# Order of loads and one-hot tables in the routing part of a one-core top-2 mixture-of-experts kernel

## Chip, cores and metric

One core of one Trainium2 chip. The metric is the device time of one execution in microseconds (us); lower is better. The kernel before has a median of 542.73 us over three runs (542.2 to 542.79).

## The reference

`x` is 4096 tokens (64 x 64) of 256 features, `cond_256` one vector of 64 for each row of 64 tokens. Each token goes to 2 of 8 experts, each a three-layer network 256 to 512 to 512 to 256, and the weighted sum goes through a quantized linear layer.

```python
var = mean(x * x, axis=-1); xn = rms_w * (x * rsqrt(var + EPS))
gate = xn @ wg_W + wg_b + (cond @ gg_W + gg_b)
gate_w = softmax(gate); topk_w, topk_i = top_k(gate_w, 2)
h1 = relu(x @ W1[e] + b1[e]); h2 = relu(h1 @ W2[e] + b2[e]); out_e = h2 @ W3[e] + b3[e]
y = sum over the two chosen e of topk_w * out_e
q_weight = sign(weight) * (abs(weight) > 0.5 * w_scale)        # w_scale = mean |weight|
q_input = clip(round(y / i_scale), -128, 127)                  # i_scale = max |y| / 127
out = x + q_input @ q_weight.T * w_scale * i_scale + bias
```

## The kernel before

The five engines run their own instruction streams (`block.sync`, `gpsimd`, `scalar`, `vector`, `tensor`) that meet at semaphores. There are three parts.

*Routing, to about 60 us.* SyncE (SP) loads the transposed x in 8 groups of 512 tokens (`x_feat`, L346). For each group ScalarE squares it (L549), VectorE adds and splits the sums (L745, L753), ScalarE rounds them (L556), TensorE computes the gates (`gates_by_expert` L1050, `sums_by_expert` L1056 and L1057) and, after ScalarE's copy (`copy_gates`, L563), turns them by token (`gates_by_token`, L1064). The weights of an expert are 4096 words per partition, in EC = 4 chunks of 1024: rounding a chunk is L542 on ScalarE, its rest L691 on VectorE. Those of expert 0 come in one 2 MB DMA after all x groups (L350), and ScalarE rounds chunk g - 5 after group g's work, for g = 5 to 8. VectorE then picks the two experts of each token (L775 to L800), counts the tiles of each expert and gives every pair a slot (L807 to L832).

A table by slot is built with matmuls of one-hot factors, in four quarters n. `rows_of(n)` (L856, the slot's row in its tile) and `tiles_of(n)` (L850, L853, the slot's tile) run on VectorE; for n = 2 and 3 the row factor is made by ScalarE instead (L583, L587, semaphore `rows_high`). The first two tiles' rows have tables of their own (`first_tables`, L1092), read by `first_rows` (L866 to L868), which starts the first indirect gather (L454) of 256 token rows out of x. `tables(n)` (L1102) is the whole table; `all_rows` (L886 to L889) turns it into indices to gather by, `results_rows` (L893 to L896) into indices to scatter by. `pace_of_tiles` (L875 to L880) computes tile_e and how far the weights must be by each tile.

*Tiles, about 60 to 495 us.* 35 tiles of 256 slots, sorted by expert. The turn of tile i on TensorE: layer 1 of tile i, the transposes of the rows of tile i + 1 (`transpose_rows`, L1147, waits for the gather), layer 3 of tile i - 1 (`results`, L1162 to L1164), layer 2 of tile i (L1135, L1136, L1139, as layer 1). ScalarE adds the bias (L602) and rounds (L605), VectorE makes the rest (L920) and the split features (`features`, L934, L936). GpSimd gathers the rows of tile i + 2 once those of tile i + 1 are transposed (`gather`, L479, L483), adds the output's bias to x rows (L505) and scatters the results of tile i - 1 (L499). SP loads the following experts.

*Output, about 485 to 539 us.* The pair rows come back, are weighted, quantized and multiplied.

SP's order around the change: packed values, x groups, expert 0, then, once the gates are turned, the SBUF copy of expert 0's split weights to the other side (L357, 4 MB), at once the 8 loads of token rows `x_tok` (L359, 512 KB each, needed as the residual), the signal that the copy is there, and then, after `put_ready` (L896) and the gathers of two tiles, expert 1. `keep_busy(n)` issues n fp32 matmuls of 128 x 128 that nobody reads (L1034).

## Time and profile before

| | us |
|---|---|
| median of three runs | 542.73 |
| the profiled execution, its time | 541.4 |
| the profiled execution, its span | 539.3 |
| TensorE (PE) busy | 482.7 |
| VectorE (DVE) busy | 312.4 |
| ScalarE (ACT) busy | 311.9 |
| GpSimd (POOL) busy | 207.3 |

The span runs from the first to the last instruction of the profiled execution; 2.1 us lie around it. From 100 to 400 us TensorE is busy 99% of the time, so the tiles set that stretch; in the first 60 us it is busy for 40. The granted clock is TensorE's, as a share of full speed: 1.00 is 2.4 GHz, 0.50 is 1.2 GHz.

### The profile page before, as it was taken

The page shows a single profiled execution, that of the slowest core. Times are in us where ns is not written, and L with a number is a line of the kernel's source. Part 1 is how long each engine was busy: PE and PEld are TensorE (multiplying, and loading weights), DVE is VectorE, ACT ScalarE, POOL GpSimd, SP SyncE. Part 2 cuts the span into 40 slices and gives each one's busy share as a digit, 9 for nine tenths or more (in the row PEclk, how much of TensorE's full clock was granted, in tenths as well). Part 3 has the DMA queues.
Part 4 walks back from the last instruction along what each step waited for, and adds up shares of the span by engine and source line. Part 5 has one row for each costly group of instructions (what it writes and reads, how often), then busy time and mean ns, then how long its engine had stood idle before and what let it go on. Part 6 is the DMA issues. An engine that isn't in the chain of part 4 may idle for free.

```text
span 539.3 us, 13019 instructions
## 1 busy us (share of the span) xinstructions
PE 482.7 (90%) x3905; PEld 457.0 (85%) x3906; DVE 312.4 (58%) x486; ACT 311.9 (58%) x595; POOL 207.3 (38%) x351
## 2 busy tenths in 40 slices
PE   7928599999999999999999999999999999984354
PEld 2218499999999999999999999999999999983343
DVE  3698655466437744764377443853774763434866
ACT  5734664575458744854577446844874764457444
POOL 5000434545334445444344454543444543431300
PEclk9967599999999999999999999999999999996659
DMA  7569518115111231151112311151111147543208
GB/s 276 226 243 315 184 40 333 54 45 204 47 40 39 83 151 53 44 194 58 39 39 78 156 54 43 49 204 39 39 39 39 55 141 244 145 118 97 78 24 289
DMA packets 27872, 62.55 MB, mean 116 GB/s; under 512 B 3024, under 2 KB 19920, under 8 KB 26576
## 3 DMA queue, kind: packets, MB, share of 16 engines
q1 hardware_dynamic: 20384, 42.03, 21.9%
q0 software_dynamic: 6912, 18.88, 11.1%
q10 hardware_dynamic: 560, 1.44, 0.7%
q8 instruction: 8, 0.13, 0.1%
q14 instruction: 8, 0.07, 0.0%
HBM read 44.78 MB, written 13.37 MB: 108 GB/s over the span
## 4 chain that ended last, share of the span: by engine, by line
PE 79%; DVE 7%; DMA 6%; ACT 3%; issue 2%; SPq 1%; POOLq 1%; POOL 0%; DVEq 0%; ACTq 0%
PE bank L1135 19%; PE bank L1136 18%; PE bank L1139 18%; PE bank L1162 7%; PE bank L1163 6%; PE bank L1164 6%; DMA stage<-in_w 3%; PE bank L1147 3%; DMA rows<-in_x,take_row 1%; DMA stage<-pair_rows 1%; DVE room L1018 1%; POOLq L53 1%; SPq L346 1%; PE bank L1222 1%; ACT stage L651 1%
## 5 line engine op out<-in xcount | busy, mean ns | idle before, releaser
L602 ACT ACTIVATE bank<-bank,packed_sb 128x256 f32<-128x256 f32 x280 | 113.0, 443 | 146.2 <-PE bank L1139 129.3
L1135 PE MATMUL bank<-h1T_rounded,ring 128*128 128x256 f32 x560 | 139.1, 282 | 1.1 <-DVE h1T_rest L920 1.1
L1136 PE MATMUL bank<-h1T_rounded,ring 128*128 128x256 f32 x560 | 139.0, 281 | 0.0
L920 DVE TENSOR_TENSOR h2T_rest<-bank,h2T_rounded 128x512 fp32r<-128x512 f32 x70 | 46.9, 687 | 104.1 <-ACT h2T_rounded L605 104.1
L1135 PEld LDWEIGHTS bank<-h1T_rounded,ring 128*128 128x128 f32 x560 | 105.5, 188 | 1.5 <-issue 1.5
L1136 PEld LDWEIGHTS bank<-h1T_rounded,ring 128*128 128x128 f32 x560 | 105.4, 188 | 0.0
L499 POOL DMA_INDIRECT pair_rows<-y_both,put_now x70 | 75.9, 1084 | 57.5 <-DVE y_both L945 31.5
L1139 PE MATMUL bank<-h1T_rest,ring 128*128 128x256 f32 x560 | 89.2, 281 | 0.0
L1162 PE MATMUL bank<-ring,h2T_rounded 128*128 128x256 f32 (+1 forms) x280 | 83.0, 296 | 6.6 <-issue 6.6
L483 POOL DMA_INDIRECT rows<-in_x,take_now x72 | 71.3, 990 | 41.2 <-POOL take_now L479 30.2
L691 DVE TENSOR_TENSOR ring<-stage,ring (+1 forms) x60 | 69.6, 1220 | 21.8 <-ACT ring L542 21.8
L1163 PE MATMUL bank<-ring,h2T_rounded 128*128 128x256 f32 (+1 forms) x280 | 79.9, 285 | 0.0
L1164 PE MATMUL bank<-ring,h2T_rest 128*128 128x256 f32 (+1 forms) x280 | 79.8, 285 | 0.0
L920 DVE TENSOR_TENSOR h1T_rest<-bank,h1T_rounded 128x512 fp32r<-128x512 f32 x70 | 48.2, 690 | 49.3 <-ACT h1T_rounded L605 49.3
L1139 PEld LDWEIGHTS bank<-h1T_rest,ring 128*128 128x128 f32 x560 | 76.2, 188 | 0.0
L1135 PE MATMUL bank<-xt_rounded,ring 128*128 128x256 f32 x280 | 73.9, 285 | 1.6 <-DVE xt_rest L936 1.6
L542 ACT ACTIVATE ring<-stage (+1 forms) x60 | 58.9, 1047 | 27.7 <-issue 25.3
L1136 PE MATMUL bank<-xt_rounded,ring 128*128 128x256 f32 x280 | 73.6, 285 | 0.0
L479 POOL COPY take_now<-take_row 128x1 int32 (+1 forms) x72 | 10.9, 182 | 147.5 <-PE bank L1147 140.7
L1162 PEld LDWEIGHTS bank<-ring,h2T_rounded 128*128 128x128 f32 x280 | 53.8, 192 | 8.6 <-issue 8.3
L1139 PE MATMUL bank<-xt_rest,ring 128*128 128x256 f32 x280 | 56.6, 284 | 0.0
L1135 PEld LDWEIGHTS bank<-xt_rounded,ring 128*128 128x128 f32 x280 | 53.5, 191 | 2.2 <-issue 2.2
(211 smaller groups left out, 702.3 us busy)
## 6 DMA issues: line engine op xcount, KB each, us to landing
stage<-in_w SPq DMA_DIRECT2D x8, 2048.0 KB, 7.4
slot<-in_xT SPq DMA_DIRECT2D x8, 512.0 KB, 9.2
ring<-ring SPq DMA_DIRECT2D x1, 4096.0 KB, 17.6
room<-in_x SPq DMA_DIRECT2D x8, 512.0 KB, 10.8
room<-pair_rows SPq DMA_DIRECT2D x4, 1024.0 KB, 5.6
stage<-pair_rows SPq DMA_DIRECT2D x4, 1024.0 KB, 5.5
out<-room SPq DMA_DIRECT2D x8, 512.0 KB, 3.6
rows<-in_x,take_now POOLq DMA_INDIRECT x72
```

Source lines behind the costliest of these rows:

```text
L483: nc.gpsimd.indirect_dma_start(rows[h][:, :], None, x, bass.IndirectOffsetOnAxis(ap=take_now[h][:, 0:1].bitcast(U32), axis=0)).then_inc(ga ...
L499: nc.gpsimd.indirect_dma_start(pair_rows, bass.IndirectOffsetOnAxis(ap=put_now[h][:, 0:1].bitcast(U32), axis=0), y[h][:, :], None).then_in ...
L542: nc.scalar.activation(ring[:, bass.ds(side * SLOT + piece % EC * (2 * CH), CH)], raw_chunk(piece), ACT.Copy).then_inc(chunks_rounded, 1)
L602: last = nc.scalar.activation(part, part, ACT.Relu, bias=bias[:, bass.ds(e * MK + (2 * b + m), 1)])
L691: V.tensor_tensor(ring[:, bass.ds(at + CH, CH)], raw_chunk(piece), ring[:, bass.ds(at, CH)].bitcast(F32), ALU.subtract).then_inc(chunks_do ...
L920: V.tensor_tensor(dst[1][:, col], psum[b][:, :], dst[0][:, col].bitcast(F32), ALU.subtract).then_inc(ready, 1)
L1135: PE.matmul(dst, rounded, part, start=(k == 0), stop=False)
L1136: PE.matmul(dst, rest, part, start=False, stop=False)
L1139: last = PE.matmul(dst, rounded, src[1][:, k * TW:(k + 1) * TW], start=False, stop=(k == chunks - 1))
L1162: PE.matmul(dst, part[0], rounded, start=(k == 0), stop=False)
L1163: PE.matmul(dst, part[0], rest, start=False, stop=False)
L1164: last = PE.matmul(dst, part[1], rounded, start=False, stop=(k == MK - 1))
```

## The change

SP loads expert 0 as four pieces of 512 KB, one behind each of x groups 4 to 7, each with a semaphore of its own for which ScalarE waits before it rounds that chunk. The signals for expert 0's weights come after the copy to the other side. The 8 loads of token rows are issued only when the gathered rows of tiles 0 and 1 have landed (each `gathered` at 32), each with its own semaphore; GpSimd waits for the first before it adds the bias for tile 0, and for the other seven after the scatter of tile 0. VectorE makes `tiles_of(1)` straight after `first_rows`, puts `pace_of_tiles` and the two comparisons for is_first and is_second into the turn of tile 0, behind `all_rows`, and makes the row factor of the last quarter itself (`rows_of(3)`), where ScalarE made it. TensorE gets dummy matmuls in three places (6 before the gates, 5 and 6 around `tables(1)`), and waits for `extra_ready` after the transposes of tile 0, no longer before them.

```diff
--- before.py
+++ after.py
@@ -234,12 +234,13 @@
         ffn_in = sem("ffn_in")
         bias_in = sem("bias_in")
         feat_in = [sem(f"feat_in{n}") for n in range(NX)]
-        tok_in = sem("tok_in")
+        tok_in = [sem(f"tok_in{n}") for n in range(NX)]
         squares_done, squares_added = sem("squares_done"), sem("squares_added")
         sums_rounded, sums_ready = sem("sums_rounded"), sem("sums_ready")
         gateT_done, gateT_copied, gateT_turned = sem("gateT_done"), sem("gateT_copied"), sem("gateT_turned")
         first_ready, first_done = sem("first_ready"), sem("first_done")
         side_copied = sem("side_copied")
+        piece_in = [sem(f"piece_in{n}") for n in range(EC)]
         expert_in = [sem(f"expert_in{n}") for n in range(2)]
         slots_ready = sem("slots_ready")
         in_tile_ready, tokens_ready = sem("in_tile_ready"), sem("tokens_ready")
@@ -345,25 +346,26 @@
             for g in range(NX):
                 sp.dma_start(x_feat[:, :, g * TG:(g + 1) * TG],
                              xT[:, g * TG:(g + 1) * TG].rearrange("(k p) t -> p k t", p=P)).then_inc(feat_in[g], 16)
+                if g >= NX - EC:
+                    piece = g - (NX - EC)
+                    sp.dma_start(raw_chunk(piece), w[:, piece * CH:(piece + 1) * CH]).then_inc(piece_in[piece], 16)
 
             def load_expert(e, slot):
                 sp.dma_start(stage[:, slot * WE:(slot + 1) * WE], w[:, bass.ds(e * WE, WE)]).then_inc(expert_in[slot], 16)
 
-            load_expert(0, 0)
-            sp.wait_ge(expert_in[0], 16)
-            sp.sem_inc(raw_ready, FILL)
             sp.wait_ge(gateT_turned, NX)
             sp.wait_ge(chunks_done, EC)
             sp.dma_start(ring[:, SLOT:2 * SLOT].bitcast(F32), ring[:, 0:SLOT].bitcast(F32)).then_inc(side_copied, 16)
+            sp.wait_ge(side_copied, 16)
+            sp.sem_inc(raw_ready, FILL)
+            sp.sem_inc(chunks_rounded, EC)
+            sp.sem_inc(chunks_done, EC)
+            for h in range(2):
+                sp.wait_ge(gathered[h], 32)
             for g in range(NX):
                 sp.dma_start(x_tok[:, g * GC * H:(g + 1) * GC * H].rearrange("p (c h) -> p c h", c=GC),
-                             x[g * TG:(g + 1) * TG, :].rearrange("(c p) h -> p c h", p=P)).then_inc(tok_in, 16)
-            sp.wait_ge(side_copied, 16)
-            sp.sem_inc(chunks_rounded, EC)
-            sp.sem_inc(chunks_done, EC)
+                             x[g * TG:(g + 1) * TG, :].rearrange("(c p) h -> p c h", p=P)).then_inc(tok_in[g], 16)
             sp.wait_ge(put_ready, 1)
-            for h in range(2):
-                sp.wait_ge(gathered[h], 32)
             load_expert(1, 1)
             sp.wait_ge(expert_in[1], 16)
             sp.sem_inc(raw_ready, FILL)
@@ -371,7 +373,7 @@
                 for slot in range(2):
                     sp.wait_ge(chunks_done, turn * 2 * FILL + (slot - 1) * FILL)
                     load_expert(2 * turn + slot, slot)
-                    sp.wait_ge(expert_in[slot], 16 * turn + 16)
+                    sp.wait_ge(expert_in[slot], 16 * turn + 16 * slot)
                     sp.sem_inc(raw_ready, FILL)
 
             def wait_scatters(col):
@@ -510,15 +512,19 @@
                 if isinstance(tile, int) and n == 0:
                     pool.wait_ge(take_ready, 1)
                     pool.wait_ge(ffn_in, 32)
-                    pool.wait_ge(tok_in, 16 * NX)
                 if not last:
                     gather(tile, n + 2)
+                if isinstance(tile, int) and n == 0:
+                    pool.wait_ge(tok_in[0], 16)
                 if n < FULL:
                     add_bias(tile, n)
                 if isinstance(tile, int) and n == 1:
                     pool.wait_ge(put_ready, 1)
                 if later(tile, n, 1):
                     scatter(tile, n - 1)
+                if isinstance(tile, int) and n == 1:
+                    for g in range(1, NX):
+                        pool.wait_ge(tok_in[g], 16)
 
             turns(pool, turn)
 
@@ -570,7 +576,7 @@
                 if g >= 2:
                     copy_gates(g - 2)
                 if 5 <= g < 5 + EC:
-                    act.wait_ge(raw_ready, EC)
+                    act.wait_ge(piece_in[g - 5], 16)
                     round_chunk(g - 5, 0)
 
             act.dma_start(b3_b[:, :], b3.rearrange("e m -> (e m)").partition_broadcast(P)).then_inc(bias_in, 16)
@@ -578,14 +584,13 @@
             act.wait_ge(mean_ready, 1)
             nc.scalar.activation(root[:, :], mean_sq[:, :], ACT.Sqrt).then_inc(root_ready, 1)
             act.wait_ge(slots_ready, 1)
-            for n in range(2, 4):
-                for c in range(HC):
-                    last = nc.scalar.activation(onehot_r[n][:, c // 2, :, c % 2], each_r[:, :, 0], ACT.Square, scale=-1.0,
-                                                bias=slot_high[:, (n - 2) * HC + c:(n - 2) * HC + c + 1])
-                last.then_inc(distances, 1)
-                act.wait_ge(distances, n - 1)
-                nc.scalar.activation(onehot_r[n], onehot_r[n], ACT.Relu, scale=-1.0, bias=one_e[:, 0:1]
-                                     ).then_inc(rows_high, 1)
+            for c in range(HC):
+                last = nc.scalar.activation(onehot_r[2][:, c // 2, :, c % 2], each_r[:, :, 0], ACT.Square, scale=-1.0,
+                                            bias=slot_high[:, c:c + 1])
+            last.then_inc(distances, 1)
+            act.wait_ge(distances, 1)
+            nc.scalar.activation(onehot_r[2], onehot_r[2], ACT.Relu, scale=-1.0, bias=one_e[:, 0:1]
+                                 ).then_inc(rows_high, 1)
 
             def expert(tile, n):
                 if isinstance(tile, int) and n < 2:
@@ -953,6 +958,9 @@
                     features(tile, n + 1)
                 if isinstance(tile, int) and n == 0:
                     all_rows()
+                    pace_of_tiles()
+                    V.tensor_tensor(by_ce(is_first[:, :]), e_of, over_e(which[:, 0, :]), ALU.is_equal)
+                    step(V.tensor_tensor(by_ce(is_second[:, :]), e_of, over_e(which[:, 1, :]), ALU.is_equal))
                 if later(tile, n, 1):
                     results(tile, n - 1)
                 if not last:
@@ -965,15 +973,13 @@
                     weights_of_pairs(2 * n)
                     weights_of_pairs(2 * n + 1)
 
-            pace_of_tiles()
+            tiles_of(1)
             V.tensor_tensor(by_ce(prob[:, :]), by_ce(prob[:, :]), over_e(top[:, :]), ALU.subtract
                             ).then_inc(logits_ready, 1)
-            V.tensor_tensor(by_ce(is_first[:, :]), e_of, over_e(which[:, 0, :]), ALU.is_equal)
-            step(V.tensor_tensor(by_ce(is_second[:, :]), e_of, over_e(which[:, 1, :]), ALU.is_equal))
-            tiles_of(1)
+            tiles_of(2)
             features(0, 0)
-            tiles_of(2)
             tiles_of(3)
+            rows_of(3)
             dve.wait_ge(extra_ready, 1)
             turns(dve, turn)
 
@@ -1040,6 +1046,7 @@
             keep_busy(3)
             pe.wait_ge(packed_in, 16)
             PE.matmul(p_small[0:NB, 0:E], condT_sb[:, :], gg_sb[:, :], start=True, stop=True).then_inc(cond_done, 1)
+            keep_busy(6)
             pe.wait_ge(wgf_ready, 1)
 
             def gates_by_expert(g):
@@ -1096,8 +1103,10 @@
 
             def tables(n):
                 pe.wait_ge(tokens_ready, n + 1)
-                if n >= 2:
-                    pe.wait_ge(rows_high, n - 1)
+                if n == 2:
+                    pe.wait_ge(rows_high, 1)
+                elif n == 3:
+                    pe.wait_ge(rows_ready, 3)
                 for c in range(HC):
                     last = PE.matmul(p_table[n // 2][:, 0:NU], onehot_r[n][:, c // 2, :, c % 2],
                                      onehot_t[n][:, c // 2, :, c % 2],
@@ -1108,7 +1117,9 @@
             first_tables(0)
             first_tables(1)
             tables(0)
+            keep_busy(5)
             tables(1)
+            keep_busy(6)
 
             def weights(side, first, k, width, col, cols):
 
@@ -1122,8 +1133,6 @@
                 else:
                     filled = pe.value_load(table[0:1, bass.ds(tile + n, 1)], min_val=EC - less, max_val=FILL * E - less)
                     pe.wait_ge(chunks_done, filled)
-
-            pe.wait_ge(extra_ready, 1)
 
             def layer(psum, side, first, chunks, src, done):
 
@@ -1184,6 +1193,7 @@
                     layer(p_l2, n % 2, W2O // CH, MK, h1T, l2_done)
 
             transpose_rows(0, 0)
+            pe.wait_ge(extra_ready, 1)
             turns(pe, turn)
```

## Rows read from the trace of the kernel before

**Rows 1.** TensorE's waits, 75 to 480 us (us in total, times, longest).
```profile
PE bank L1135 <- DVE h1T_rest L920: 0.5, 1, 0.5
```

**Rows 2.** The chain that ended last, in order of time (start, us, what).
```profile
6.07 16.05 DMA stage<-in_w
...
54.48 5.83 DMA rows<-in_x,take_row
60.35 0.70 PE bank L1147 x2
```

**Rows 3.** Timeline of ScalarE, 20 to 32 us (start, us, instruction, idle before and its releaser).
```profile
22.18 1.06 ACT L542 ACTIVATE ring<-stage 128x1024 fp32r<-128x1024 f32 x1 [2.45 <-SPq L354]
...
30.98 0.59 ACT L563 ACTIVATE room<-bank 9x512 f32<-9x512 f32 x1
```

**Rows 4.** Timeline of TensorE, 9 to 25 us.
```profile
10.31 0.40 PE L1056 MATMUL bank<-h1T_rounded,ninth 128*9 128x512 f32 x1
...
22.72 1.88 PE L1050 MATMUL bank<-slot,gate_in 128*9 128x512 f32 x4
```

**Rows 5.** Timeline of VectorE, 32 to 58 us.
```profile
32.45 0.18 DVE L775 TENSOR_SCALAR small<-bank 128x32 f32<-128x32 f32 x1
...
49.27 1.22 DVE L856 TENSOR_TENSOR room<-small,stage 128x2048 f16<-128x2048 f16 x1
...
51.32 0.89 DVE L853 TENSOR_TENSOR room<-room,stage 128x1408 f16<-128x1408 f16 x1
...
52.52 0.17 DVE L868 TENSOR_SCALAR take_row<-stage 128x4 int32<-128x4 f32 x1
...
54.86 0.41 DVE L971 TENSOR_TENSOR is_first_sb<-y_both,which 128x256 f32<-128x256 f32 x1
```

**Rows 6.** Timeline of TensorE, 41 to 63 us.
```profile
41.27 9.02 PE L1034 MATMUL bank<-ident 128*128 128x128 f32 x60
...
52.27 1.09 PE L1102 MATMUL bank<-room 128*128 128x88 f16 x16 [1.09 <-DVE room L853]
57.52 1.35 PE L1102 MATMUL bank<-room 128*128 128x88 f16 x16 [4.15 <-DVE room L853]
...
62.64 0.55 PE L1135 MATMUL bank<-xt_rounded,ring 128*128 128x256 f32 x1 [1.60 <-DVE xt_rest L936]
```

**Rows 7.** Timeline of TensorE, 67 to 79 us.
```profile
69.69 0.36 PE L1135 MATMUL bank<-h1T_rounded,ring 128*128 128x256 f32 x1 [0.58 <-DVE h1T_rest L920]
...
78.31 0.60 PE L1147 MATMUL bank<-ident,rows 128*128 128x128 f32 x4
```

**Rows 8.** Windows of the trace: engines' busy us, then TensorE's granted clock, DMA share, GB/s.
```profile
52.00:53.00 1.00, 0.73 (x14) 0.73 (x15) 0.93 (x5) 0.97 (x2) 0.01 (x1) 0.81 0.95 308
...
62.60:66.30 3.70, 3.66 (x17) 3.69 (x18) 3.27 (x4) 0.72 (x2) 2.15 (x2) 0.50 0.23 71
```

**Rows 9.** Timeline of GpSimd, 54 to 82 us.
```profile
54.48 0.95 POOL L454 DMA_INDIRECT rows<-in_x,take_row  x1 [0.31 <-issue]
...
74.28 0.94 POOL L483 DMA_INDIRECT rows<-in_x,take_now  x1 [0.30 <-issue]
...
80.09 1.11 POOL L483 DMA_INDIRECT rows<-in_x,take_now  x1 [0.81 <-POOL take_now L479]
```

**Rows 10.** DMA queues, 54.2 to 56.0 us: packets, MB, share of 16 engines.
```profile
q1 hardware_dynamic: 667, 0.66, 109.6%
```

**Rows 11.** DMA queues, 73.9 to 77.5 us.
```profile
q0 software_dynamic: 96, 0.26, 24.7%
```

**Rows 12.** DMA queues, 78.8 to 84.5 us, the queues that moved anything.
```profile
q1 hardware_dynamic: 111, 1.82, 85.0%
q14 instruction: 1, 0.01, 0.3%
```

**Rows 13.** Timeline of VectorE, 71 to 75 us.
```profile
71.62 0.20 DVE L889 TENSOR_SCALAR take_row<-stage 128x84 int32<-128x84 f32 x1
74.28 0.69 DVE L920 TENSOR_TENSOR h2T_rest<-bank,h2T_rounded 128x512 fp32r<-128x512 f32 x1 [2.45 <-ACT h2T_rounded L605]
```

## The prediction

> **What bounds the kernel now.** I read the waits of TensorE first, then the chain of work that ended last, then the timelines of single engines from 5 to 85 us, then windows for the clock and the DMA queues. From 75 to 480 us TensorE waits for another engine only once, for 0.5 us [rows 1]: the tiles are bound by TensorE's own work, and the change touches nothing of a later tile. So what it is worth is how much earlier TensorE starts on the tiles, less what it then waits for in the first two. Every number below is a shift against the trace of before.
>
> Ahead of the tiles the chain has two long DMA pieces [rows 2]: expert 0's weights from 6.07 to 22.12, and the second half of the first gather, issued at 54.48 and landed at 60.31. The reader should see that neither is slow by itself. The weights queue behind all x groups, and the gather shares the engines with the token rows.
>
> **Part 1, weights in pieces.** ScalarE sits idle for 2.45 us until the 2 MB are there, rounds the first chunk at 22.18 and has no gap worth naming until its last copy at 30.98 [rows 3]. The transfer ended at 22.12 with everything behind it, so pieces in turn with x groups 4 to 7 end at about the same time; piece 0 is then there some 8 us earlier (three groups and three pieces of 0.5 MB follow it, and the 2 MB of weights at the end took about 6 us of the 16), and x group 7 comes some 5 us later than now, near 20 us, for a use at 23.6. ScalarE could go on at 19.73, 2.45 us earlier. TensorE can't follow all of it. It starts gates group 6 at 22.72 [rows 4]; a group costs 1.88 for the gates, some 0.56 for the sums and 0.34 for the turning, so group 7's gates start at 25.5, its last sums at 28.2 after a second round of sums and turning (0.9), done at 28.75. ScalarE's copy of group 6 waits for sums done at 27.85, then come the last chunk (1.04, to 29.45) and the last copy, at 29.5 against 30.98. VectorE splits the last chunk from 29.5 to 30.7 (1.22 us) where it now ends at 32.45 [rows 5]. Gain 1.8 us. Bounds: 1.0, if group 6 or 7 of x lands a microsecond late, to 2.45.
>
> The six dummy matmuls ahead of the gates: 60 instructions, that is 30 such matmuls, took 9.02 us [rows 6], 0.30 each as a mean over both clock levels, so 1.8 us here. They begin at 3.6 and end by 5.4 to 6.2, where the first gates start at 5.36. Cover: the first sums start at 10.31 on VectorE's word [rows 4], and the gates of groups 0 and 1 are done by about 9.8. Nothing; without those 0.5 us of cover it would be the delay of the first gates, up to 0.8 us.
>
> **Part 2, the gather and what stands behind it.** VectorE's work from 32.45 to `first_rows` is unchanged, so take_row, written at 52.52 [rows 5], comes at 50.7. GpSimd's second instruction ended at 55.43 and the rows landed 4.9 us later [rows 2, 9]. While it waited, the hardware queue of the token rows had all the engines: 109.6% of them and no packet of the gather's queue from 54.2 to 56.0 [rows 10]. With nothing else running, the gather of tile 2 (instruction ends at 75.22) has its packets between 74.6 and about 76.8 [rows 9, 11], 1.6 to 2.2 us after the instruction. So the first rows would land at 53.6 plus 2 = 55.6 instead of 60.31, 4.7 us earlier.
>
> TensorE isn't ready for them that early. `tables(0)` at 50.5 and 1.1 us long, five dummies (1.5 us; 2.1 at the low clock), `tables(1)`, whose operand VectorE now has at 52.7 instead of 57.5 (the pace tables and comparisons, 52.6 to 55.3, no longer stand before it, and tiles_of is 2 times 0.89 [rows 5]), 1.35 us as now [rows 6], then six dummies, 1.8 us. That is 56.5, and with 0.7 us for the transposes 57.2, where they now end at 61.05 [rows 2]. Shift 3.85 us, bounds 3.0 (all eleven dummies at the low clock) to 4.4. GpSimd has written `extra` at 58.46 minus 1.8 = 56.7, so the wait that is moved behind the transposes costs nothing; before the move it would have cost 0.2. Behind it stand only the turns of TensorE.
>
> VectorE does features of tile 0 next, and is free: tiles_of(1), the subtraction and tiles_of(2) end by 54.9. Then tiles_of(3) and rows_of(3), 1.8 + 1.22 [rows 5], end 3 us after the features, when ScalarE has just rounded the first half of h1. ScalarE loses its second set of one-hots (7 us, which would have ended at 59.2 in the new time, before its first work on tile 0 at about 60); nothing is gained here by that alone. Layer 1 of tile 0 starts at 58.8 and, at the same clock, lasts as long.
>
> **The clock in tile 0.** Now layer 1 of tile 0 runs at 0.50 up to 66.3 [rows 8], 3.7 us of it, for a cost of 1.8 us against the full clock. The clock had fallen at 52.6 (0.81 in that window [rows 8]) behind 1.09 us of idleness [rows 6] and a run of tiny matmuls. The dummies fill the time from 51.5 to 56.5, so it may well be back at 1.00 by then, but 1.6 us of waiting for the features stand between the transposes and layer 1 [rows 6]. I expect it low again in or before layer 1, so shift stays 3.85; the other end is 5.6.
>
> **The pace tables in turn 0.** 2.7 us (52.6 to 55.3 [rows 5]) go behind `all_rows`, which ends at 71.82. VectorE was idle for 2.45 us before its next work at 74.28 [rows 13]. It is late by 0.2 us there; nobody waits for that half before layer 3, and `paced` is up 3 us before turn 1. Nothing.
>
> **Part 3, the token rows where they go to.** SP now issues them when tile 1's rows have landed, about 62.9. They are 4.2 MB; at the some 350 GB/s of [rows 10] (0.66 MB in 1.8 us) they run from 63.5 to 75.5. In that stretch falls the gather of tile 2. Now it ends its second instruction 5.5 us after layer 2 of tile 0 starts (75.22 against 69.69 [rows 7, 9]) and TensorE takes its rows at 78.31, 8.6 after that start, without a wait. With landing near 76.8 there are 1.5 us to spare. Under the token rows the landing takes 4.9 us instead of some 1.6: 3.3 more, less 1.5, a wait of 1.8 us. Layer 2 of tile 1 now waits 0.5 us for VectorE [rows 1], which comes out of it. Net 1.3 us lost; bounds 0, if the gather gets its share at once, and 4. On GpSimd, adding the bias, the scatter of tile 0 and the gather of tile 3 are behind the new waits, but the first token rows land by 66 and the last by 76, before the scatter. On SP expert 1 now queues behind them and lands near 82.5, where it now lands at 86.7; its first chunk is rounded at 106. Nothing.
>
> A second row says how a gather fares: the one at 80.09 [rows 9], issued while expert 1's 2 MB ran, had no packet until 84.5; the hardware queue alone moved data [rows 12]. The Trainium skill, "DMA: Bandwidth & Descriptors", section on queues, rings and completion order, says that each DMA engine takes turns between its queues, packet by packet. By that rule the gather's 0.26 MB would take twice their time, under 1 us more, inside the 1.5 us that are spare, and the sum would be 1.3 us better. Here the rows disagree with it.
>
> **The sum.** 3.85 - 1.3 = 2.55 us off the profiled execution's 541.4, so 538.9. Its span is 539.3. The median of the runs shown is 1.3 above the profiled one, and the shift applies to it as well: 542.73 - 2.5 = 540.2.
>
> **Rivals.**
> (A) *The clock falls in the new wait.* A wait of 1.8 us in TensorE's stream is longer than the 1.09 us before the fall at 52.6. At half speed for 3.7 us, as in tile 0 [rows 8], it costs 1.8 more: 3.85 - 1.3 - 1.8 = 0.75, 542.0. For it: the fall at 52.6. Against it: that one had small matmuls around it, this one has dense layers on both sides and two transposes within it.
> (B) *The gather isn't held up,* or hides in the spare 1.5 us: shift 3.85 to 5.6, 538.9 to 537.1. For it: from 56.0 on both queues' packets moved side by side, and the rows that TensorE needs are only 0.26 MB [rows 11]. Against it: [rows 10, 12]. This is also what the Trainium skill's rule on turns between queues (same page and section) would make of it.
> (C) *Slower.* As [rows 12] has it, the gather gets nothing until the hardware queue is empty. Then it starts at 75.5 and lands at 76.8 to 77.5, against a need at 74.4 (low clock in tile 0). A wait of 2.4 to 3.1, less 0.5, and 1.8 for the clock: 3.7 to 4.4, and with the early bound of the dummies (3.0) the sum is 0.7 to 1.4 slower, 543.4 to 544.1. It decides once the landing is more than 1.7 us behind TensorE's need and the dummies keep TensorE to 58. In [rows 9 to 11] the gather got packets from 56.0 on, with token rows still in flight, which speaks against a full block.
> (D) *Tile 0 runs at the full clock and nothing falls later:* 5.6 - 1.3 = 4.3, 538.4.
> (E) *The pieces do nothing,* because TensorE or a late x group takes all of it: 2.55 - 1.8 = 0.75, 542.0.
>
> **Chances.** Forecast (2 to 3.2 off) 0.38, A 0.24, B 0.18, C 0.07, D 0.08, E 0.05. A spreads by half a microsecond to both sides of 0.75, so a good third of it is over the 1.1 us (0.2%) that a measurement of this kernel can tell from no change; so 0.73 faster, 0.20 the same, 0.07 slower. The range leaves out C and the far end of B: 537.6 to 542.6.
>
> **What would show it.** ScalarE's idle 2.45 us ahead of the first chunk gone, and L775 at 30.6 on VectorE. The first gather landing about 2 us behind GpSimd, transposes of tile 0 ending near 57.2, layer 1 starting at 58.8. In the window of layer 1 of tile 0 the clock, 0.5 or 1.0. A wait of TensorE for the DMA of rows ahead of tile 2's transposes, about 1.8 us, near 74, with the token rows in flight, and the clock behind it. From 85 us on both timelines the same but for the shift. Wrong would be: no such wait, or a layer 2 of tile 0 that starts later than 66.

## The result and the profile after

| | before | after |
|---|---|---|
| median, us | 542.22 (540.72 to 542.79, 7 runs) | 537.14 (535.55 to 539.06, 7 runs) |
| profiled execution: time / span, us | 541.4 / 539.3 | 536.06 / 534.1 |
| mean granted clock of it | 0.944 | 0.962 |

The ratio is 0.9909, with a 95% interval of 0.9891 to 0.9928: 0.9% or about 5.1 us faster. Forecast were 540.2 and a range from 537.6; the sign was right, the gain was twice the forecast, and the median lies 0.5 us below the range.

The page first. The granted clock, by slices of 13.4 us; before, then after:

```profile
PEclk9967599999999999999999999999999999996659
```
```profile
PE 481.5 (90%) x3939; PEld 457.5 (86%) x3940; DVE 313.6 (59%) x487; ACT 305.1 (57%) x578; POOL 207.3 (39%) x351
...
PEclk9978999999999999999999999999999999997668
```

TensorE's busy time is what it was (482.7 before). What differs stands in the clock, in the third to fifth digit (27 to 67 us) and among the last four.

The chain of waits of after, from take_row to the rows of tile 2 (start, us, what):

```profile
50.98 0.18 DVE take_row L873
...
51.45 1.55 POOL rows L456
53.00 0.31 issue
53.30 3.35 DMA rows<-in_x,take_row
56.70 0.45 PE bank L1156 x2
...
68.95 5.79 DMA rows<-in_x,take_now
```

Of the two DMA pieces of [rows 2], the weights' 16 us are gone from the chain and the gather's 5.83 is 3.35. A new one of 5.79 stands in tile 1's turn. The engines one by one (start, us, instruction, idle before and its releaser): ScalarE where it waited in [rows 3], VectorE as in [rows 5, 13], GpSimd as in [rows 9].

```profile
19.39 0.59 ACT L569 ACTIVATE room<-bank 9x512 f32<-9x512 f32 x1 [0.97 <-PE bank L1064]
19.89 1.04 ACT L548 ACTIVATE ring<-stage 128x1024 fp32r<-128x1024 f32 x1
```
```profile
30.88 0.18 DVE L780 TENSOR_SCALAR small<-bank 128x32 f32<-128x32 f32 x1
...
51.05 0.88 DVE L855 TENSOR_TENSOR room<-small,stage 128x1408 f16<-128x1408 f16 x1
51.97 0.89 DVE L858 TENSOR_TENSOR room<-room,stage 128x1408 f16<-128x1408 f16 x1
52.78 0.42 DVE L977 TENSOR_TENSOR prob<-prob,small 128x256 f32<-128x256 f32 x1
53.12 0.88 DVE L855 TENSOR_TENSOR room<-small,stage 128x1408 f16<-128x1408 f16 x1
54.03 0.89 DVE L858 TENSOR_TENSOR room<-room,stage 128x1408 f16<-128x1408 f16 x1
...
68.92 0.69 DVE L925 TENSOR_TENSOR h2T_rest<-bank,h2T_rounded 128x512 fp32r<-128x512 f32 x1
```
```profile
51.45 1.55 POOL L456 DMA_INDIRECT rows<-in_x,take_row  x1 [41.84 <-DVE take_row L873]
53.30 1.52 POOL L456 DMA_INDIRECT rows<-in_x,take_row  x1 [0.31 <-issue]
...
68.95 0.94 POOL L485 DMA_INDIRECT rows<-in_x,take_now  x1 [0.30 <-issue]
```

ScalarE has its first chunk at 19.89 without the 2.45 us of waiting, and VectorE's split is done 1.57 us earlier (30.88 against 32.45). The `f16` rows are `tiles_of(1)` and `tiles_of(2)`, and beside them the first gather's two instructions take 1.55 and 1.52 us. Before, the second took 0.95 [rows 9] and the first 1.19:

```profile
52.99 1.19 POOL L454 DMA_INDIRECT rows<-in_x,take_row  x1 [43.38 <-DVE take_row L868]
```

L925 at 68.92 has no wait in front: VectorE comes to it from the pace tables, 4.75 us after layer 2 of tile 0 starts (4.59 before), and TensorE never waits for it.

TensorE, which answers to [rows 6, 7], and its windows, which answer to [rows 8] (busy us of PE, PEld, DVE, ACT, POOL, then granted clock, DMA share, GB/s):

```profile
51.38 1.35 PE L1040 MATMUL bank<-ident 128*128 128x128 f32 x10
52.92 0.82 PE L1111 MATMUL bank<-room 128*128 128x88 f16 x16 [0.19 <-DVE room L858]
53.58 1.57 PE L1040 MATMUL bank<-ident 128*128 128x128 f32 x12
54.98 0.38 PE L1156 MATMUL bank<-ident,rows 128*128 128x128 f32 x2
56.70 0.44 PE L1156 MATMUL bank<-ident,rows 128*128 128x128 f32 x2 [1.33 <-DMA rows<-in_x,take_row]
...
58.74 0.36 PE L1144 MATMUL bank<-xt_rounded,ring 128*128 128x256 f32 x1 [1.60 <-DVE xt_rest L941]
...
64.17 0.36 PE L1144 MATMUL bank<-h1T_rounded,ring 128*128 128x256 f32 x1 [0.58 <-DVE h1T_rest L925]
...
74.06 0.44 PE L1156 MATMUL bank<-ident,rows 128*128 128x128 f32 x2 [1.10 <-DMA rows<-in_x,take_now]
74.79 0.44 PE L1156 MATMUL bank<-ident,rows 128*128 128x128 f32 x2 [0.29 <-DMA rows<-in_x,take_now]
```
```profile
52.00:53.00 1.00, 0.81 (x9) 0.62 (x8) 1.00 (x2) 0.73 (x1) 1.00 (x1) 1.00 0.00 0
...
58.70:62.00 3.30, 3.26 (x32) 3.25 (x33) 2.73 (x4) 1.53 (x4) 2.15 (x2) 1.00 0.19 51
...
72.50:75.00 2.50, 1.11 (x9) 0.66 (x8) 2.29 (x8) 1.90 (x4) 0.00 (x0) 1.00 1.05 359
```

Layer 1 of tile 0 starts at 58.74 (forecast 58.8), but it now runs at 1.00 where it ran at 0.50: its way to layer 2 takes 5.43 us instead of 7.05. The clock rose at 43.3 and did not fall before 483.6. The wait ahead of tile 2's transposes is there, 1.4 us in two pieces. That gather's second instruction ends at 69.89. From 67 to 72 us the software queue q0, which carries the gathers, has no packet; the hardware queue q1, with the token rows, has the engines. The queue lines of 70 to 72 us:

```profile
q1 hardware_dynamic: 747, 0.74, 109.8%
```

From 72 to 74 us the gather's packets run, beside 473 of the token rows:

```profile
q0 software_dynamic: 91, 0.26, 37.3%
```

The rest of the difference is behind the tiles. Layer 3 of the last tile, before and after:

```profile
487.67:493.42 5.75, 5.45 (x24) 5.19 (x24) 0.00 (x0) 5.03 (x13) 0.00 (x0) 0.54 0.30 107
```
```profile
483.38:488.34 4.96, 4.66 (x24) 4.45 (x24) 0.00 (x0) 4.28 (x11) 0.00 (x0) 0.66 0.36 125
```

The shift of one trace against the other, milestone by milestone:

| milestone | before | after | earlier by |
|---|---|---|---|
| VectorE behind the weights | 32.45 | 30.88 | 1.57 |
| layer 1 of tile 0 | 62.64 | 58.74 | 3.90 |
| layer 2 of tile 0 | 69.69 | 64.17 | 5.52 |
| layer 2 of tile 1 | 82.26 | 77.92 | 4.34 |
| last layer 3 | 487.67 | 483.38 | 4.29 |
| its end (VectorE takes the result) | 493.42 | 488.34 | 5.08 |
| span | 539.3 | 534.1 | 5.2 |

### The profile page after: what moved, and what is told of

It is laid out like the page before. It is cut to its first block, busy times and chain, and to the rows that moved or that the text cites. A ratio compares the mean times of both kernels' runs of the same rounds, so it can differ in the third digit from the quotient of the medians.

```text
span 534.1 us, 13079 instructions
## 1 busy us (share of the span) xinstructions
PE 481.5 (90%) x3939; PEld 457.5 (86%) x3940; DVE 313.6 (59%) x487; ACT 305.1 (57%) x578; POOL 207.3 (39%) x351
## 4 chain that ended last, share of the span: by engine, by line
PE 80%; DVE 8%; DMA 5%; issue 2%; ACT 2%; POOLq 1%; POOL 1%; SPq 0%; DVEq 0%; ACTq 0%
PE bank L1144 18%; PE bank L1148 18%; PE bank L1145 18%; PE bank L1171 7%; PE bank L1172 6%; PE bank L1173 6%; PE bank L1156 3%; DVE room L1024 2%; DMA slot<-in_xT 2%; PE bank L1057 1%; DMA rows<-in_x,take_now 1%; DMA stage<-pair_rows 1%; POOLq L53 1%; DMA rows<-in_x,take_row 1%; ACT stage L656 1%
## 5 line engine op out<-in xcount | busy, mean ns | idle before, releaser
L925 DVE TENSOR_TENSOR h2T_rest<-bank,h2T_rounded 128x512 fp32r<-128x512 f32 x70 | 47.0, 689 | 102.8 <-ACT h2T_rounded L610 102.7
L925 DVE TENSOR_TENSOR h1T_rest<-bank,h1T_rounded 128x512 fp32r<-128x512 f32 x70 | 48.3, 691 | 48.2 <-ACT h1T_rounded L610 48.2
L1144 PE MATMUL bank<-xt_rounded,ring 128*128 128x256 f32 x280 | 72.9, 282 | 1.7 <-DVE xt_rest L941 1.6
L548 ACT ACTIVATE ring<-stage (+1 forms) x60 | 58.8, 1047 | 26.1 <-issue 26.1
L1145 PE MATMUL bank<-xt_rounded,ring 128*128 128x256 f32 x280 | 72.6, 282 | 0.0
```

The source lines that it names most:

```text
L548: nc.scalar.activation(ring[:, bass.ds(side * SLOT + piece % EC * (2 * CH), CH)], raw_chunk(piece), ACT.Copy).then_inc(chunks_rounded, 1)
L925: V.tensor_tensor(dst[1][:, col], psum[b][:, :], dst[0][:, col].bitcast(F32), ALU.subtract).then_inc(ready, 1)
L1144: PE.matmul(dst, rounded, part, start=(k == 0), stop=False)
L1145: PE.matmul(dst, rest, part, start=False, stop=False)
```

## The experiments

Each kernel was timed beside the kernel before on the same chip, and the ratios are to that. The medians of before beside them go from 541.58 to 543.95, so kernels are compared by ratio, or by medians where they ran on the same chip. "The token-row loads" are SP's 8 loads.

### Pieces alone, on the kernel before

```diff
+                if g >= NX - EC:
+                    sp.dma_start(raw_chunk(piece), w[:, piece * CH:(piece + 1) * CH]).then_inc(piece_in[piece], 16)
...
-            load_expert(0, 0)
...
-                    act.wait_ge(raw_ready, EC)
+                    act.wait_ge(piece_in[g - 5], 16)
```

> The kernel before with part 1 alone: expert 0's weights in four pieces between the x groups, all else as before. Theory (the gain is a sum of separate terms): VectorE's first instruction behind the chunks at 30.9 where before has 32.45, everything behind it 1.6 us earlier up to the output, tile 0 still at the low clock; 1.6 us faster than before. Rival (the pieces do nothing that lasts, since the first gather still lands with the end of the token rows): the token rows also start 1.6 earlier, but if their end is set by something else the shift is gone at the first tile: 0 to 0.5 us faster.

Measured: 540.44 us, ratio 0.9958 (0.9942 to 0.9975), 1.7 us by the medians. ScalarE's first chunk comes at 20.67 with no wait for it. VectorE is done at 31.66, 0.8 us later than in after, and the reason stands in TensorE's first gates. Here, and then in after, where six dummies run ahead of them:

```profile
5.41 6.37 PE L1052 MATMUL bank<-slot,gate_in 128*9 128x512 f32 x8 [1.81 <-DMA slot<-in_xT]
```
```profile
6.09 3.60 PE L1057 MATMUL bank<-slot,gate_in 128*9 128x512 f32 x8
```

The eight take 6.37 us instead of 3.60, so the first sums start at 11.71 instead of 9.91, and 0.8 us of that is still there at the gates of group 5 (20.41 against 19.63). Tile 0 is cold (clock down from 55.4 to 65.6).

By the medians the pieces alone are worth about what the working gave them. This trace, of the slowest of the four executions (541.61), doesn't show it as far as the tiles: the gather's second instruction starts 0.76 us earlier than before (53.72), but the rows land behind the token rows at 60.10, 0.2 earlier than before (60.31), and layer 1 of tile 0 starts at 62.44, 0.2 earlier. That is the rival of the expectation. What the faster executions did there, no trace shows.

### Token-row loads late alone, on the kernel before

```diff
-            for g in range(NX):
-                sp.dma_start(x_tok[...], x[...]).then_inc(tok_in, 16)
             sp.wait_ge(side_copied, 16)
...
-            sp.wait_ge(put_ready, 1)
             for h in range(2):
                 sp.wait_ge(gathered[h], 32)
+            for g in range(NX):
+                sp.dma_start(x_tok[...], x[...]).then_inc(tok_in[g], 16)
+            sp.wait_ge(put_ready, 1)
...
```

> The kernel before with only the token rows moved behind the gathers of tiles 0 and 1 (and GpSimd's waits for them). Theory: the first gather lands 3 us earlier, near 57, but TensorE can't use it, because tables(1) waits for VectorE until 57.5 and ends at 58.9; transposes of tile 0 end near 59.7 instead of 61.05, 1.3 us earlier; then TensorE waits some 1.4 us for the rows of tile 2, of which 0.5 was waiting before, so 0.9 is lost. Sum 0.4 us faster than before, the same within noise. Rival (moving the token rows is where the whole gain comes from): 3 us or more faster.

Measured: 542.74 us, ratio 1.0006 (0.9990 to 1.0022): no change. The trace has rival A in full. Layer 1 of tile 0 starts 1.2 us earlier (61.44), layer 2 only 0.4 (69.25, the clock is down to 66.9), then TensorE waits for tile 2's rows and the clock falls again:

```profile
79.93 1.02 PE L1151 MATMUL bank<-ident,rows 128*128 128x128 f32 x3 [1.90 <-DMA rows<-in_x,take_now]
```
```profile
80.60:83.90 3.30, 3.30 (x16) 3.30 (x17) 2.37 (x4) 0.00 (x0) 1.55 (x4) 0.50 1.08 445
```

By itself, this part gives back in tile 1 more than it gains in tile 0: layer 2 of tile 1 starts at 85.11, 2.9 us later than before. This execution (543.13) is one of the longer of its ten, which go from 541.01 to 543.84.

### The change without its dummy matmuls

```diff
-            keep_busy(6)
             pe.wait_ge(wgf_ready, 1)
...
             tables(0)
-            keep_busy(5)
             tables(1)
-            keep_busy(6)
```

> The changed kernel without its three new groups of dummy matmuls (6, 5 and 6). Theory (the dummies are what keeps the clock at 1.00 through tile 0): granted clock 0.50 in layer 1 of tile 0, layer 2 of tile 0 starts 1.6 us later than in the changed kernel, 1.6 us slower. Rival (luck of the clock's phase, dummies don't matter): tile 0 at 1.00 in some runs and at 0.50 in others in both kernels, no difference in the median beyond 0.5 us. Second rival (the dummies only delay the transposes): 0 to 1 us faster.

Measured: 541.58 us, ratio 0.9968 (0.9943 to 0.9993). That is 3.2 us less gain than after's ratio, twice what was expected for them. Layer 1 of tile 0 starts at 58.62, as with the dummies, so they neither delay nor speed the way there. But the clock is down from 53.3 to 63.6, and layer 2 starts at 66.25 instead of 64.17. Then the gather of tile 2 takes 5.6 us to land, and a second fall (77.2 to 80.6) comes with the wait for it:

```profile
77.60 1.16 PE L1153 MATMUL bank<-ident,rows 128*128 128x128 f32 x4 [2.58 <-DMA rows<-in_x,take_now]
```
```profile
58.60:62.60 4.00, 3.98 (x19) 4.00 (x20) 2.69 (x3) 1.02 (x3) 2.12 (x2) 0.50 0.25 70
78.00:80.50 2.50, 2.50 (x14) 2.44 (x13) 2.06 (x4) 0.00 (x0) 0.86 (x3) 0.50 0.99 420
```

2.1 us of the loss are tile 0's and 2.3 those of tile 1's turn (layer 2 of tile 1 starts at 82.34); the last layer 3 is 4.3 us later than in after. The trace is of one of the two longest of six executions (542.06); two others took 539.08 and 538.75 at a mean clock of 0.952 and 0.953 instead of 0.944, so not every execution has to lose all of this. The two parts alone add up to some 2 us (2.3 and -0.3 by their ratios), as this kernel has (1.7), and the whole change has 4.9 by its ratio: the missing 3 us come with the dummies.

### Only the first six dummies taken away

```diff
             PE.matmul(p_small[0:NB, 0:E], condT_sb[:, :], gg_sb[:, :], start=True, stop=True).then_inc(cond_done, 1)
-            keep_busy(6)
             pe.wait_ge(wgf_ready, 1)
```

> The changed kernel without the six dummies ahead of the gates; the eleven around tables(1) stay. Theory (the early six have cover and bring nothing): same start of the part behind the chunks (30.6 to 31.7, by the landing of the x groups), within 0.3 us of the changed kernel. Rival (they bring the gates of groups 0 and 1 to the full clock earlier): sums of group 0 up to 1 us later without them and 0.5 to 0.8 us slower.

Measured: 537.09 us beside 537.20 for the change on the same chip; ratio 0.9932 (0.9914 to 0.9951). Layer 1 of tile 0 starts at 58.31, its layer 2 at 63.75, the last layer 3 at 483.39, all as with them. The first eight gates take 5.44 us here, and the first sums start at 10.61 instead of 9.91; what is lost there is absorbed by waits for x (VectorE is done at 30.56, against 30.88). The trace without any dummies has VectorE done at 30.59, that of the pieces alone at 31.66. With the six it was 30.88 and 30.71 in the two traces of the change, and 31.66 in one where x group 1 landed late (last rows on ScalarE). So what the six are worth at the start, nothing or up to 0.8 us, is not shown. The loss of the kernel without any dummies belongs to the eleven around `tables(1)`.

### Token-row loads behind tile 2's gather

```diff
             for h in range(2):
-                sp.wait_ge(gathered[h], 32)
+                sp.wait_ge(gathered[h], 48)
```

> The changed kernel with the token rows issued when the rows of tile 2 have landed (SP waits for 48 instead of 32 on both semaphores). Theory (TensorE's waits of 1.1 + 0.3 us ahead of tile 2's transposes come from the token rows): those waits gone, rows landing near 71.5, layer 2 of tile 1 waits about 0.5 us for VectorE as in the kernel before; 0.9 us faster than the changed kernel. Expert 1 lands some 6 us later, near 89, before its first use at about 101, so nothing is lost. Rival (the indirect gather is slow by itself, whatever else runs): the same waits, no difference. Rival (the delay moves on): TensorE waits later for expert 1's weights or the rows of tile 3, as long or longer.

Measured: 538.31 us, ratio 0.9932 (0.9909 to 0.9956): no gain over the change. TensorE takes tile 2's rows at 73.93 without a wait, which shows that the loads were what held up the gather. But in this trace the clock is down from 58.1 to 61.5, layer 1 of tile 0 starts at 58.60 and layer 2 at 65.32, 6.72 us where after has 5.43; and the delay has moved. GpSimd comes to its next gather only after waiting for the token rows (SP issues them from 72.84 to 80.09, and expert 1 behind them), and TensorE's waits from 62 to 480 us name late rests of h2 (ahead of layer 3) and late weights instead:

```profile
90.04 0.31 POOL L481 COPY take_now<-take_row 128x1 int32 x2 [5.30 <-DMA room<-in_x]
```
```profile
PE bank L1171 <- DVE h2T_rest L925: 1.0, 1, 1.0
PE bank L1144 <- DVE ring L696: 0.8, 1, 0.8
```

The last layer 3 starts at 484.91, 1.5 us later than in after.

### Token-row loads back in their old place

```diff
             sp.dma_start(ring[:, SLOT:2 * SLOT].bitcast(F32), ring[:, 0:SLOT].bitcast(F32)).then_inc(side_copied, 16)
+            for g in range(NX):
+                sp.dma_start(x_tok[...], x[...]).then_inc(tok_in[g], 16)
             sp.wait_ge(side_copied, 16)
...
-            for g in range(NX):
-                sp.dma_start(x_tok[...], x[...]).then_inc(tok_in[g], 16)
```

> The changed kernel with the 8 token-row loads back in their old place, right behind the SBUF copy; all else as changed. Theory (the token rows hold up the first gather by some 3 us and the gather of tile 2 otherwise): rows of tile 0 land near 59.5 where the changed kernel has 56.7, TensorE idles for 4 us, the clock falls in it, layer 1 of tile 0 starts near 61.5 (58.7 in the changed kernel) at 0.50; no wait ahead of tile 2's transposes. Later by 2.8 + 1.7 less 0.9 to 1.1: 3.5 us slower than the changed kernel. Rival (dummies and VectorE's order do it, the token rows hardly matter): within 1 us of the changed kernel.

Measured: 543.11 us, ratio 0.9988 (0.9965 to 1.0011): 4.3 us of the change's gain lost by the ratios, 5.7 against the next kernel on the same chip, where 3.5 were expected. The rows of the first gather as they landed:

```profile
59.91 0.44 PE L1156 MATMUL bank<-ident,rows 128*128 128x128 f32 x2 [2.11 <-DMA rows<-in_x,take_row]
61.57 0.44 PE L1156 MATMUL bank<-ident,rows 128*128 128x128 f32 x2 [1.23 <-DMA rows<-in_x,take_row]
```

Layer 1 of tile 0 starts at 63.61. Against after's 58.74 that is 4.9 us, 1.4 of them older than the gather (x group 1 landed late in this trace, VectorE is done at 32.30) and 3.5 the gather's, where the expectation had 2.8. Then tile 0 is cold again (the clock is down from 62.6 to 69.5, behind the two waits for the rows that the dummies don't reach): layer 1 to layer 2 takes 7.81 us instead of 5.43, 2.4 more, where the expectation had 1.7. The wait at tile 2 is gone, which gives 1.2 back; the last layer 3 starts at 489.43.

### Last rows on ScalarE again

```diff
-            for c in range(HC):
+            for n in range(2, 4):
+                for c in range(HC):
...
             tiles_of(3)
-            rows_of(3)
...
+                if n >= 2:
+                    pe.wait_ge(rows_high, n - 1)
```

> The changed kernel with the last quarter's row factor made by ScalarE again. Theory (there was no gain in moving it by itself): ScalarE is done at 52.7 + 6.8 = 59.5, before its first work on tile 0 at 60.4, VectorE has 1.2 us less to do before the rest of h1 but waits for ScalarE there anyway; no difference, 0 to 0.3 us. Rival (ScalarE would be late for tile 0): first L607 of tile 0 later than 60.4 and layer 2 of tile 0 with it, 0.5 to 1.5 us slower.

Measured: 537.42 us, ratio 0.9877 (0.9842 to 0.9912). Tile 0 goes from layer 1 to layer 2 in 5.44 us (59.43 to 64.87), as after's 5.43; the waits at tile 2 are 1.1 and 0.5. No difference that these runs can tell: the last part of the change is worth nothing, as the working had it. The profiled execution is a long one all the same (539.59); where its time goes is in the part on what stays open.

### Token-row loads split, three early and five after tile 2's gather

```diff
+            for g in range(3):
+                sp.dma_start(x_tok[...], x[...]).then_inc(tok_in[g], 16)
             sp.wait_ge(side_copied, 16)
...
-                sp.wait_ge(gathered[h], 32)
-            for g in range(NX):
+                sp.wait_ge(gathered[h], 48)
+            for g in range(3, NX):
```

> The changed kernel with three of the eight token-row loads issued behind the SBUF copy and the other five once the rows of tile 2 have landed. The run with all eight after tile 2 lost its gain to GpSimd, which waited 5.3 us for the last token rows (to 90.0) and brought the scatter of tile 1's results, then VectorE and TensorE (0.8 + 1.0 us) late. Theory: with 2.6 MB instead of 4.2 the last token rows land near 81, before GpSimd asks for them at 86; the first gather isn't held up if the three loads are through by 51; no wait ahead of tile 2's transposes and no later one, 0.9 us faster than the changed kernel. Rival (the early three still collide with the first gather): its landing later than 57, layer 1 of tile 0 later than 59, as slow as the changed kernel or slower.

Measured: 536.85 us, ratio 0.9869 (0.9820 to 0.9919). Layer 2 of tile 0 starts when it did (64.23), and tile 1's turn has only its old half microsecond:

```profile
72.86 0.60 PE L1159 MATMUL bank<-ident,rows 128*128 128x128 f32 x4
...
76.81 0.36 PE L1147 MATMUL bank<-h1T_rounded,ring 128*128 128x256 f32 x1 [0.50 <-DVE h1T_rest L928]
```

Layer 2 of tile 1 starts 1.1 us earlier than in after, and the last layer 3 too (482.27). There the gain ends in this trace: the clock is down from 480.7 to 487.6, over all of that layer, and its end is at 488.03 against 488.34. That this execution took 538.28 us and after's 536.06 comes from behind it, from the output.

### The split, with more dummies ahead of tile 0 and in the last turn

The edit against the split:

```diff
                     transpose_rows(tile, n + 1)
+                if last:
+                    keep_busy(16, p_l1[0])
...
             transpose_rows(0, 0)
+            keep_busy(6, p_l1[1])
```

> The kernel of the split token rows with dummy matmuls in two more places: 6 between the transposes and layer 1 of tile 0 (into a bank that is free there), and 16 in the last turn ahead of the last layer 3, where TensorE idles for 4.0 us and then runs its last 24 matmuls at 0.50. Theory (what is left of the spread between executions is the clock in tile 0, and the last layer 3 costs up to 2.2 us too much): clock 1.00 through tile 0 in every run and in the last layer 3; the results of the last tile 0.8 to 2.2 us earlier than without the 16, and the slower cluster of times (near 539 in the changed kernel) gone: median 1 to 3 us under the changed kernel. Rival (the slower cluster has another cause): still two clusters, median within 1 us of the changed kernel.

Measured: 538.32 us, ratio 0.9899 (0.9848 to 0.9949): not better. The dummies do lift the clock over the last layer 3, but they can't start before TensorE comes out of 2.8 us in which it is given nothing, and end when the layer would be half done:

```profile
481.04 3.83 PE L1043 MATMUL bank<-ident 128*128 128x128 f32 x32 [2.81 <-issue]
484.62 0.36 PE L1174 MATMUL bank<-ring,h2T_rounded 128*128 x1
```
```profile
484.62:488.02 3.40, 3.09 (x27) 2.88 (x25) 0.00 (x1) 3.40 (x9) 0.00 (x0) 1.00 0.02 5
```

The layer starts at 484.62 and ends at 488.02 at full clock; in the kernel before this one it started at 482.27 and ended at 488.03 at half. What the dummies save they take.

### The changed kernel, the split and the split with six dummies, together

The changed kernel again, without an edit:

> The changed kernel itself once more, beside the variants on one chip and for a second trace. Theory (its two clusters of times, near 536 and near 539, differ by the clock in tile 0 or behind the wait for tile 2's rows): if this trace's execution is in the slower cluster, it shows a fall of the clock between 56 and 80 us that the first trace does not have, and tile 0 or the turn of tile 1 1.7 us longer. Rival (it is the start: the x groups land later in some executions): VectorE's first instruction behind the chunks up to 1.5 us later, clock as in the first trace.

Measured: 537.20 us, ratio 0.9920 (0.9904 to 0.9936). Its trace repeats the first: layer 1 at 58.47, layer 2 at 63.91, waits of 1.8 and 0.3 at tile 2, last layer 3 at 483.70, its end at 488.37, and no fall of the clock from 42.8 to 483.1.

The split again, as above:

> The kernel with three token-row loads early and five after tile 2's rows again, in more rounds. Theory: 0.9 to 1.4 us faster than the changed kernel (last layer 3 of the tiles started at 482.3 against 483.4 in the traces). Rival: no difference in the medians beyond 0.3 us, since the clock falls as often.

Measured: 536.35 us, ratio 0.9908 (0.9894 to 0.9921); layer 2 of tile 1 at 76.20, last layer 3 at 482.35, its end at 487.89. Better by 0.8 in the medians, with intervals that overlap.

The split with six dummies between the transposes and layer 1 of tile 0:

```diff
             transpose_rows(0, 0)
+            keep_busy(6, p_l1[1])
             pe.wait_ge(extra_ready, 1)
```

> The split token rows with 6 dummy matmuls between the transposes and layer 1 of tile 0 only; the 16 of the last turn are left out, since they started at 481.0 behind 2.8 us in which TensorE issued nothing, and ended 2.4 us after the last layer 3 could have begun. Theory: clock 1.00 from 44 us to the end of the tiles, the last layer 3 at 482 again; 0 to 1.5 us faster than the split alone, by how often that one's clock falls in tile 0. Rival (the clock in tile 0 isn't what spreads the times): the same as the split alone.

Measured: 536.21 us, ratio 0.9887 (0.9870 to 0.9904), the lowest of the three. It is faster than the kernel before, and by 1.0 us in the medians than the changed one, where the two intervals just touch; so that step is likely and not settled. Its profiled execution is the slowest of its five (538.28; the others 534.19 to 536.70), and the trace says what the split still risks. The gather of tile 3 is issued at 75.75, behind the five loads and expert 1's 2 MB, and lands 11.8 us later (chain, then TensorE):

```profile
75.75 11.79 DMA rows<-in_x,take_now
```
```profile
87.58 0.44 PE L1159 MATMUL bank<-ident,rows 128*128 128x128 f32 x2 [2.07 <-DMA rows<-in_x,take_now]
```

In the other three traces with this order of loads (the split twice, and the split with more dummies) the same rows are there when TensorE comes for them at 85.42, 84.81 and 85.12.

## Why the prediction was wrong by half, point by point

**The baseline.** 0.5 of the 3.1 us between 540.2 and 537.14 is the median of before, 542.73 over three runs and 542.22 over seven. The rest is the shift: 5.1 in the medians and 5.3 in the traces, forecast 2.5.

**Part 1, the pieces.** 1.8 forecast, 1.57 in the trace, 1.7 alone. ScalarE could start at 19.89 instead of the forecast 19.73, and the last split ends at 30.9. Right in the change, where the token rows are out of the way. The run of the pieces alone supports the price by its medians, but not by its trace: with the token rows in their old place only 0.2 us reached tile 0 there.

**Part 2, the shift of tile 0.** 3.85 forecast, 3.90 measured, from two terms that were each off by a microsecond; that they met again at 3.9 is luck. I had taken GpSimd's instructions from [rows 9] unchanged, but the edit puts `tiles_of(1)` beside them and they take 0.9 us more in all. The kernels with the old order of VectorE have 1.19 and 0.95 (token rows late alone), those with the new one 1.55 and 1.52, also where the token rows are back in their old place; so it is the order of VectorE and not the DMA traffic. The rows landed at 56.65 instead of 55.6. The instruction ends at 54.82 and the landing is 1.8 us later, which was forecast as 2. TensorE on the other hand was ready for the second half at 55.3 instead of 56.5, because dummies and `tables(1)` ran at the full clock. It waited for the rows, where the working let the rows wait for it.

The Trainium skill, "SBUF — State Buffer", section "Who interferes with whom" and the one on the two sides of SBUF, says that a VectorE instruction with two SBUF inputs contends with a GpSimd instruction that reads SBUF, and that whichever starts first has the shared ports for its whole length. The rows agree that the two meet; for the gather they don't agree in size: its instructions grew by 0.36 and 0.57 us, with over 1.4 us of VectorE's work beside each. In size it is borne out in the output of four traces (see what stays open), where one VectorE instruction of 0.48 us takes 4.72.

**The clock in tile 0: the step that failed.** I expected it "low again in or before layer 1" and gave the case with the full clock (D) a chance of 0.08. It was 1.00 in both traces of the changed kernel, without the fall at 52.6 that the kernel before has, and the shift at layer 2 is 5.52: a term of 1.6 us. The reason given was the 1.6 us of idleness for the features. Together with 1.33 us for the rows they stand in after's trace and nothing fell. The dummies decided it in these traces: without them the same start of layer 1 is cold and costs 2.1, and of the seventeen the eleven around `tables(1)` are the ones that matter. I had written what they do, fill 51.5 to 56.5, and then priced them by what they delay and not by what the clock does behind them. The outcome is not sure in every execution: the clock was also low in tile 0 with the loads behind tile 2's gather, which doesn't differ from the changed kernel up to there, for a cost of 1.3.

**Part 3, the wait at tile 2.** Wait 1.8 forecast, 1.4 measured; net of the 0.5 of [rows 1] 1.3 forecast, 1.18 measured (5.52 to 4.34). The gather lands 4.9 us after its instruction, exactly as [rows 2, 9] had it in the other place; with the loads moved away the wait is gone (twice: loads behind tile 2's gather, and split). Part of the delay can be seen in the queues: behind its second instruction the gather has no packet for 2.1 us, until 72 us, and then its packets run side by side with the token rows'. Before, it had none for 0.6 us [rows 10], and behind expert 1 none from its instructions to 84.5 [rows 12]. So rival B, a gather that isn't held up, is out, and so is a full block until the hardware queue is empty (rival C). The Trainium skill's turns between queues ("DMA: Bandwidth & Descriptors", section on queues, rings and completion order), as the prediction had weighed them, would have left no wait here; packets side by side from 72 us on agree with them, the 2.1 us without any don't, and the landing 4.9 us behind the instruction decides. Why the first packets come so late, no run here shows. The clock did not fall in this wait, nor in one of 2.1 us in the other trace of the changed kernel; it did where the wait was 1.90 and 2.58 us (token rows late alone, no dummies). Rival A thus describes something that happens, in two traces whose tile 0 was cold. But they differ in another way too: the waits without a fall come in two pieces, the longer of them 1.10 to 1.80 us, and those with one are in one piece. What decides is not separated.

**The pace tables, the early dummies, the last rows.** Nothing each, as forecast. The early dummies did speed up the first eight gates (3.60 us in after, 5.01 to 6.37 in traces without them), which the working did not see; that this was worth anything at the tiles is not shown.

**The last layer 3.** A term that the working did not have. The clock falls within the 4.0 us in which TensorE is given no work ahead of that layer, or right behind them, in every trace but that with dummies there. In after it falls at 483.6 and is back at 487.0, inside the layer; in before it is down from 486.1 to 492.9, all through it. 0.79 us (4.96 against 5.75 us). I can't tie it to the change: the clock is back inside the layer in both traces of after and in five more, the token rows late alone among them, and low all through in before, the pieces alone, the kernel without dummies and the three of the split that have none there.

**The sum.** Measured: 1.57 + 2.33 to the start of tile 0, + 1.62 clock, - 1.18 wait, - 0.05, + 0.79 last layer 3, + 0.12 behind it = 5.2, the difference of the spans. With the forecast's terms and a warm tile 0 it was case D, 4.3, and so 538.4, inside the range; what lies below is the last layer (0.8), which may be chance, and the baseline (0.5).

**What stays open.** The changed kernel's executions spread over 3.5 us (535.55 to 539.06), those of before over 2.1, and its longer ones have a mean clock of 0.956 against 0.960 and more in the shorter. Both traces are of short ones. A cold tile 0 in the others would fit by its size, but no trace of the changed kernel shows it.

Another source of long executions is in the traces, and it isn't the clock. In the output VectorE weights and adds the last of its three quarters (eight instructions of 0.48 us) while GpSimd comes to a sum of its own, one instruction of about 4.6 us. In ten of the fourteen traces VectorE is through in time. In the other four (token rows back in their old place, last rows on ScalarE, the split, the split with more dummies) GpSimd starts first, and the eighth instruction takes 4.72 us. In that of the last rows on ScalarE, all 24 of them (ns shortest, median, longest, then first and last start), and GpSimd's sum:

```profile
L994 DVE SCALAR_TENSOR_TENSOR stage<-stage,pair_w,room x24: 472/479/4717, 489.8 to 503.8; 128x256 f32<-128x256 f32 x24
503.55 4.64 POOL L535 TENSOR_TENSOR stage<-stage,room 128x2048 f32<-128x2048 f32 x1 [10.10 <-ACT stage L657]
```

From the last results to the scale of the output it is 25.6 us there and 23.6 in after, so 2.0 us are lost. This execution, 539.59, is as long as the changed kernel's long ones, with the clock at 1.00 from tile 0 to the last layer 3. The four were timed together, beside the highest median of before (543.95; 541.6 to 542.2 elsewhere), which would fit if before was hit as well. Which of the two sources the changed kernel's long executions have, their mean clock of 0.956 doesn't tell (0.960 here). Nor is it settled by how much the split beats the changed kernel.

## What to carry to other kernels

Price a change that closes or opens a gap in TensorE's stream twice, once for the gap and once for the clock of the dense work behind it; here the second (1.6 to 2.1 us in tile 0) was as large as what the pieces gave, and the two main parts, which came to 2 us both alone and together without dummies, came to 4.9 with them. A load that nobody is waiting for yet should not be queued ahead of a gather that someone is: wherever the 4 MB of token rows stood in one piece, the next gather or GpSimd itself was held up, and splitting them kept TensorE from waiting in three traces of four. And when work is moved on VectorE, look at what GpSimd does beside its new place; in the output a few tenths of a microsecond in GpSimd's start decided over 2.0 us.

## What the runs showed of the hardware

- GpSimd's first indirect DMA instructions took 1.55 and 1.52 us beside VectorE's 16-bit one-hots with both inputs in SBUF, 1.19 and 0.95 without them beside it. Small GpSimd instructions suffer as well: the one on 128x3 that took 0.87 beside them before takes 0.27 in after, where VectorE is idle.
- A VectorE instruction of 0.48 us with two SBUF inputs took 4.72 us when GpSimd's sum of 128x2048 (4.5 to 4.6 us, both inputs in SBUF) had started first, in four traces.
- The first gather landed 1.8 us after its second instruction with no loads ahead of it, that or another gather 4.9 to 5.6 behind token rows, and one 11.8 us after its issue behind 2.5 MB of token rows and 2 MB of weights. Behind the token rows its queue had no packet for the first 2.1 us; then packets of both queues ran side by side.
- Waits of 1.4 to 2.1 us in tile 1's turn, in two pieces of at most 1.80 with dense work on both sides, left the clock at 1.00 in four traces; 1.9 and 2.6 us in one piece came with a fall in two others. In tile 0 the same sequence of work was followed by a fall in one trace (loads behind tile 2's gather) and not in those of the change, the last rows on ScalarE, the split and the one without the early dummies, so that a forecast has to keep both ends.
- Entering the last turn TensorE is given nothing for 2.8 us, with no other engine to wait for (4.0 us to the last layer 3), and the clock falls there, or right behind it, in every trace without dummies at that place.
